# First tiles of a dense graph build laid out as pairs, and the counts evicted source part outermost

## The edit

The first planes are cut into two pairs of tiles, each laid out as a more's plane is: the columns of one tile are 2 elements apart, those of the stationary key one hots 4. The one hots and the products of a unit are still one VectorE operation each, now of 6 rows of 250 elements where there were 3 of 500. `firsts` gets the matching order (pair, field, tile), for which the ScalarE copy of two fields becomes two copies; the table `iota4` is not made any more. In the eviction of the counts the loops are turned: the high part of the source is outermost and the ten destinations of the block innermost, in place of the reverse; the same elements go to the same places.

```diff
 HOTS = QUAD * 3 * LO
+WEIGHTS = QUAD * 3 * WCOLS
+def products_of(pairs):
+    return pairs * HOTS + QUAD * (P - LO)
...
-        firsts = NORM_full[:, 0:6 * FIRSTS // 2].bitcast(BF16).rearrange("p (k g) -> p k g", k=6)
+        firsts = NORM_full[:, 0:6 * PAIRS * QUAD // 2].bitcast(BF16).rearrange("p (w b k t) -> p w b k t", w=2, k=3, t=QUAD)
+        firsts_at = firsts[:, :, 0:BLOCKS, :, :].rearrange("p w (a b) k t -> p b t w k a", b=BATCH)
...
-        def keys_view(plane, tiles):
-            return plane[:, 0:2 * P * tiles].rearrange("p (m j t) -> p t j m", j=2, t=tiles)
+        def keys_view(plane, h):
+            return plane[:, h * HOTS:h * HOTS + QUAD * 2 * P].rearrange("p (m j t) -> p t j m", j=2, t=QUAD)
...
-                fin(V.tensor_copy(iota4, iota_f.unsqueeze(2).to_broadcast([P, P, UNIT])))
...
-                def one_hots(plane, tiles, iota, keys):
-                    return V.tensor_tensor(plane[:, 0:3 * LO * tiles].rearrange("p (k n t) -> p k n t", k=3, t=tiles),
-                                           iota[:, 0:LO, :].unsqueeze(1).to_broadcast([P, 3, LO, tiles]),
-                                           keys.unsqueeze(2).to_broadcast([P, 3, LO, tiles]), ALU.is_equal)
+                def one_hots(plane, pairs, keys):
+                    return V.tensor_tensor(plane[:, 0:pairs * HOTS].rearrange("p (k n t) -> p k n t", n=LO, t=QUAD),
+                                           iota2[:, 0:LO, :].unsqueeze(1).to_broadcast([P, 3 * pairs, LO, QUAD]),
+                                           keys.unsqueeze(2).to_broadcast([P, 3 * pairs, LO, QUAD]), ALU.is_equal)
...
+                def products(plane, pairs, weights):
+                    low = plane[:, 0:pairs * HOTS].rearrange("p (h k n t) -> p h k n t", k=3, n=LO, t=QUAD)[:, :, 2, :, :]
+                    return V.tensor_tensor(plane[:, products_of(pairs):planes_of(pairs)].rearrange("p (h k n t) -> p h k n t", k=3, n=WCOLS, t=QUAD)[:, :, :, 0:LO, :],
+                                           low.unsqueeze(2).to_broadcast([P, pairs, 3, LO, QUAD]),
+                                           weights.rearrange("p (h k) t -> p h k t", k=3).unsqueeze(3).to_broadcast([P, pairs, 3, LO, QUAD]), ALU.mult)
...
-                C.activation(firsts[:, 2:4, 0:GROUPS].rearrange("p k (a q) -> p q k a", q=SPAN)[:, q, :, :], got[:, 1:3, :], ACT.Copy).then_inc(firsts_copied, 1)
+                to = firsts_at[:, q // QUAD, q % QUAD, :, :, :]
+                C.activation(to[:, 0, 2, :], got[:, 1, :], ACT.Copy)
+                C.activation(to[:, 1, 0, :], got[:, 2, :], ACT.Copy).then_inc(firsts_copied, 1)
...
-                    C.activation(counts_out[slot][0:LO, :, d:d + QUAD * GROUP].rearrange("p h (g d) -> p g d h", g=QUAD), both[:, :, 0:KEYS].rearrange("p g (d h) -> p g d h", h=HI), ACT.Copy).then_inc(block_copied, 1)
+                    C.activation(counts_out[slot][0:LO, :, d:d + QUAD * GROUP].rearrange("p h (g d) -> p h g d", g=QUAD), both[:, :, 0:KEYS].rearrange("p g (d h) -> p h g d", h=HI), ACT.Copy).then_inc(block_copied, 1)
...
-                def weights_of(plane, tiles, t, bank):
+                def weights_of(plane, pairs, h, t, bank):
                     for j in range(2):
                         for k in range(3):
-                            first = products_of(tiles) + k * tiles * WCOLS
-                            to, past = KEYS + 1 + j * LO, first + tiles * LO
+                            first = products_of(pairs) + h * WEIGHTS + k * QUAD * WCOLS
+                            to, past = KEYS + 1 + j * LO, first + QUAD * LO
```

More of the change, by code:

```diff
@@ L40, with planes_of @@
 TABLE = BATCH + 1 + SPAN
-def products_of(tiles):
-    return tiles * (3 * LO + P - LO)
-def planes_of(tiles):
-    return products_of(tiles) + tiles * 3 * WCOLS
 HOTS = QUAD * 3 * LO
-PRODUCTS = products_of(QUAD)
-PLANES = planes_of(QUAD)
+WEIGHTS = QUAD * 3 * WCOLS
+def products_of(pairs):
+    return pairs * HOTS + QUAD * (P - LO)
+def planes_of(pairs):
+    return products_of(pairs) + pairs * WEIGHTS
 KCOLS = COLS + 2 * QUAD
-FIRSTS = UNITS * UNIT
+PAIRS = UNITS * UNIT // QUAD
 RECORD = 3
@@ L934, in products @@
-                def products(plane, tiles, weights):
-                    return V.tensor_tensor(plane[:, products_of(tiles):planes_of(tiles)].rearrange("p (k n t) -> p k n t", k=3, t=tiles)[:, :, 0:LO, :],
-                                           plane[:, 2 * LO * tiles:3 * LO * tiles].rearrange("p (n t) -> p n t", t=tiles).unsqueeze(1).to_broadcast([P, 3, LO, tiles]),
-                                           weights.unsqueeze(2).to_broadcast([P, 3, LO, tiles]), ALU.mult)
+                for pairs, planes in ((UNIT // QUAD, first_planes), (1, more_planes)):
+                    V.memset(planes[:, :, products_of(pairs):planes_of(pairs)].rearrange("p s (k n) -> p s k n", n=QUAD * WCOLS)[:, :, :, QUAD * LO:QUAD * WCOLS], 1.0)
+                    V.memset(planes[:, :, pairs * HOTS:products_of(pairs)], 0.0)
@@ L1645, in build_dense, with counts_of @@
             def build_dense():
-                def counts_of(plane, tiles, t, bank, begins):
-                    T.matmul(banks[:, bank, 0:KEYS], lows_view(plane, tiles)[:, t, :], hots_view(plane, tiles)[:, t, :], start=begins, stop=False, skip_group_check=True)
-                def weights_of(plane, tiles, t, bank):
+                def counts_of(plane, h, t, bank, begins):
+                    T.matmul(banks[:, bank, 0:KEYS], lows_view(plane, h)[:, t, :], hots_view(plane, h)[:, t, :], start=begins, stop=False, skip_group_check=True)
+                def weights_of(plane, pairs, h, t, bank):
                     for j in range(2):
                         for k in range(3):
-                            first = products_of(tiles) + k * tiles * WCOLS
-                            to, past = KEYS + 1 + j * LO, first + tiles * LO
+                            first = products_of(pairs) + h * WEIGHTS + k * QUAD * WCOLS
+                            to, past = KEYS + 1 + j * LO, first + QUAD * LO
                             low, high = (int(j == 0), int(j == 1)) if k == 2 else (0, 0)
-                            last = T.matmul(banks[:, bank, to - low:to + LO + high], keys_view(plane, tiles)[:, t, j, :],
-                                            plane[:, first - tiles * low:past + tiles * high].rearrange("p (n t) -> p t n", t=tiles)[:, t, :],
+                            last = T.matmul(banks[:, bank, to - low:to + LO + high], keys_view(plane, h)[:, t, j, :],
+                                            plane[:, first - QUAD * low:past + QUAD * high].rearrange("p (n t) -> p t n", t=QUAD)[:, t, :],
                                             start=False, stop=False, skip_group_check=True)
@@ L1663, in more @@
                     for t in range(QUAD):
[L1664 removed]
+                        counts_of(plane, 0, t, bank + t, False)
                     pe.wait_ge(more_products, s + (1 + QRING))
                     for t in range(QUAD):
[L1667 removed]
+                        last = weights_of(plane, 1, 0, t, bank + t)
                     last.then_inc(more_used, 1)
@@ L1674, in unit @@
                         pe.wait_ge(block_copied, u * 2 + (h + 1))
-                        for t in range(QUAD * h, QUAD * h + QUAD):
-                            counts_of(plane, UNIT, t, UNIT * v + t, True)
+                        for t in range(QUAD):
+                            counts_of(plane, h, t, UNIT * v + QUAD * h + t, True)
                     pe.wait_ge(first_products, u + 1)
                     for h in range(blocks):
-                        for t in range(QUAD * h, QUAD * h + QUAD):
-                            last = weights_of(plane, UNIT, t, UNIT * v + t)
+                        for t in range(QUAD):
+                            last = weights_of(plane, UNIT // QUAD, h, t, UNIT * v + QUAD * h + t)
                         last.then_inc(first_used, 1)
```

43 lines of the change are left out of this document (19 added, 24 removed).

## The program it belongs to

```python
x = _layernorm(x + _L0_gnn_ref(x, src, dst, ...))         # three times: segment_sum((x * norm)[src], dst)
x = _layernorm(x + _L1_gnn_ref(x, edge_index, ...))       # relu of an MLP per edge, summed by dst
x = _layernorm(x + _L2_gnn_ref(x, src, dst, edge_weight)) # twice: segment_sum(edge_weight * h[dst], src)
x = _layernorm(x + _L3_gnn_ref(x, edge_index, ...))       # segment_sum(h[src] * norm, dst) + self
```

## Baseline

| | |
|---|---|
| median of three runs | 7406.56 us |
| the profiled execution | 7393.93 us |
| its span | 7392.2 us |
| busy in the span: PE, PEld, DVE, ACT, POOL | 65%, 51%, 37%, 29%, 27% |
| PE busy, 40 slices of 185 us, tenths | 1888988876565669988555255555555556747665 |
| ACT busy, the same | 1145667788888850000000000000000000010010 |
| TensorE's granted clock, the same | 6999999876556569999555555555555558989977 |
| DMA busy, the same | 2012222333334339885522222222222228969755 |

### Its profile

The page is one execution under the profiler, slowest core; times in us unless marked ns, Lnnn a source line. Parts: engine busy times, 40 slices in busy tenths (PEclk is TensorE's granted clock), DMA queues, the critical chain, the costliest instruction groups (busy, mean ns, idle before and its releaser), DMA issues.

```text
span 7392.2 us, 124436 instructions
## 1 busy us (share of the span) xinstructions
PE 4838.3 (65%) x39288; PEld 3769.5 (51%) x39289; DVE 2713.2 (37%) x4429; ACT 2114.6 (29%) x2050; POOL 2003.2 (27%) x2919
## 2 busy tenths in 40 slices
PE   1888988876565669988255555555555556747665
PEld 0677777765454559988133333333333333323265
DVE  8766666543222221122233333333333331030133
ACT  1145667788888850000000000000000000010010
POOL 3332222111000000000365666666666650000000
PEclk6999999876556569999555555555555558989977
DMA  2012222333334339885522222222222228969755
GB/s 69 8 52 67 86 90 84 103 126 116 109 112 131 109 98 376 349 340 234 106 63 60 63 63 62 60 64 63 61 63 61 63 60 327 418 253 418 317 231 211
DMA packets 443175, 1061.60 MB, mean 144 GB/s; under 512 B 127013, under 2 KB 285543, under 8 KB 414216
## 3 DMA queue, kind: packets, MB, share of 16 engines
q1 hardware_dynamic: 390985, 1003.20, 37.9%
q0 software_dynamic: 52096, 57.38, 4.1%
HBM read 815.58 MB, written 244.81 MB: 143 GB/s over the span
## 4 chain that ended last, share of the span: by engine, by line
PE 28%; DVE 17%; another core or an unknown queue 17%; issue 12%; ACT 12%; DMA 8%; DVEq 3%; ACTq 2%; SPq 1%; POOLq 0%; POOL 0%
PE banks L1621 11%; PE banks L1655 8%; DMA T<-dense_w 8%; ACT T L1419 5%; ACT ACC L1419 4%; PE banks L1647 3%; PE banks L1706 2%; ACT WORK L1418 2%; DVE X L930 2%; DVE WORK L1044 2%; ACTq L391 2%; DVE WORK L1028 1%; PE banks L1593 1%; DVEq L391 1%
## 5 line engine op out<-in xcount | busy, mean ns | idle before, releaser
L694 POOL DMA_INDIRECT WORK<-table,idx x1568 | 1536.2, 980 | 1821.2 <-DVE idx L1050 870.8
L1655 PE MATMUL banks<-T 128*128 128x125 bf16 (+1 forms) x7500 | 951.7, 299 | 0.0
L1655 PEld LDWEIGHTS banks<-T 128*128 128x128 bf16 x7500 | 899.4, 145 | 77.6 <-DVE T L935 43.0
L1621 PE MATMUL banks<-WORK,T 125*128 125x192 bf16 (+1 forms) x10000 | 833.1, 247 | 63.2 <-DVE WORK L1094 63.2
L1621 PEld LDWEIGHTS banks<-WORK,T 125*128 125x128 bf16 (+1 forms) x10000 | 830.7, 99 | 65.4 <-issue 59.4
L1591 PE MATMUL banks<-WORK 128*128 128x128 bf16 x1568 | 428.9, 274 | 655.9 <-DVE WORK L1044 648.9
L1476 ACT ACTIVATE WORK<-WORK 128x512 bf16<-128x512 f32 x196 | 123.5, 630 | 2342.4 <-DVE WORK L1030 1285.7
L1419 ACT ACTIVATE T<-banks 125x500 bf16<-125x500 f32 x325 | 775.3, 2385 | 0.0
L1706 PE MATMUL banks<-T,WORK 125*64 125x391 f32 (+1 forms) x3200 | 573.6, 498 | 229.9 <-DMA T<-dense_w 188.6
L1647 PE MATMUL banks<-T 128*128 128x250 bf16 x1250 | 363.8, 401 | 543.5 <-ACT T L1419 239.3
L1419 ACT ACTIVATE ACC<-banks 125x500 bf16<-125x500 f32 x300 | 716.2, 2387 | 0.0
(11 more groups left out here) (369 smaller groups left out, 4882.5 us busy)
## 6 DMA issues: line engine op xcount, KB each, us to landing
T<-dense_c SPq DMA_DIRECT2D x200, 1562.5 KB, 8.3
T<-dense_w SPq DMA_DIRECT2D x200, 782.0 KB, 10.3
T<-dense_w SPq DMA_DIRECT2D x200, 780.5 KB, 10.4
dense_w<-WORK SPq DMA_DIRECT2D x125, 1093.8 KB
WORK<-rel_rows SPq DMA_DIRECT2D x197, 256.0 KB
WORK<-in_eaT SPq DMA_DIRECT2D x392, 128.0 KB
dense_c<-T SPq DMA_DIRECT2D x13, 3125.0 KB, 14.7
dense_c<-ACC SPq DMA_DIRECT2D x12, 3125.0 KB, 14.7
```

Of the source, the lines that this page charges most:

```text
L694: nc.gpsimd.indirect_dma_start(out=g_sb[:, u, c * D:(c + 1) * D], out_offset=None, in_=table, in_offset=bass.IndirectOffsetOnAxis(ap=idx[: ...
L1621: last = T.matmul(banks[0:cols, 2 * u + s, 0:3 * D], a_rows[:, u, h * WAYS + s * LO:h * WAYS + s * LO + cols], x123[:, h, :], start=h == 0 ...
L1655: last = T.matmul(banks[:, bank, to - low:to + LO + high], keys_view(plane, tiles)[:, t, j, :], plane[:, first - tiles * low:past + tiles ...
```

## A guess before measuring

ScalarE's counts eviction led the late stretch, TensorE was busiest early, both were high between; -55 - 114 - 481 + 1 = -649 from 7393.9 gives 6745, with 12.7 for the median 6758, say 6760 us; range 6630 to 6950.

## Measured

The changed kernel takes 6719.05 us (median of 8 runs, 6707.59 to 6727.66); the kernel before, run beside it, 7405.01 us (8 runs, 7394.88 to 7418.45). The profiled execution's span went from 7392.2 to 6711.8 us.

What follows compares the result with a forecast made beforehand.

Steps and rivals of the forecast that it cites:

- The eviction's price: ScalarE's counts eviction (L1419) of 500 columns: forecast 0.65 us against 2.39, with ends of 0.59 and 1.07.
- Late stretch: Dense build from 1627 us, 163 units: a batch of five blocks falls from 16.0 to 8.6 us, -481 us.
- TensorE near half clock: Late stretch: present pauses hold TensorE's clock there, so it needs 2.5 x 3.4 = 8.5 us per batch.
- ScalarE's own 7.4 us: Late stretch: ScalarE's time per batch, five blocks of 0.94 us plus a start of 2.7.
- Early stretch: Dense build up to 958 us, 59 units: paired weight loads save 1.13 us per unit, 67 us, less 12: -55.
- the 12 us taken back for a lower clock: Early stretch: with less for TensorE to do, some mores (extra tiles of a full block) run at half clock.
- Middle: Dense build between early and late stretches, 91 units: VectorE sets the pace, 555 us against 669, -114.
- The store of counts: Late stretch: a 3125 KB store once in five batches can hold ScalarE a few us; a little in the 8.6.
- Small edits: Firsts' copy as two operations, one table not made, one hots and products at unchanged counts: +1 us at most.

Runs made afterwards that it cites:

- runs_of_five: Changed kernel with the group outermost in the counts eviction, so bf16 is written in runs of five instead of ten: 6773.89 us, beside 7450.35 of the kernel before.
- act_loads_two_sets: Changed kernel with two register loads of five offsets at each ScalarE batch start, both sets used: 6930.67 us, 0.9301 of the kernel before.
- act_loads_early: Changed kernel with ScalarE's register loads for the next batch issued behind the fifth counts eviction: 6688.97 us, 0.9039 of the kernel before.
- pairs_only: Changed kernel with the old counts eviction put back, keeping the layout in pairs: 7292.68 us, 0.9793 of the kernel before.
- evict_only: Kernel before the change with only the new counts eviction line, old layout of the first tiles: 7035.62 us, 0.9447 of the kernel before.
- counts_in_parts: Changed kernel with each block's counts store issued in four parts behind the next block's first four batches' stores: 6765.34 us, 0.9086 of the kernel before.

## Review

### Why the prediction was right, and where not

- **The eviction's price was right.** 0.65 us was forecast and 0.61 measured. The chain of reasoning from three rows (narrow writes 4.4 ns each, rows of 64 at full rate, VectorE's stepped read free) held at both ends: runs_of_five put the cost on how the output is cut up. What exactly is paid for, the run or the 16 bytes that it touches, stays open. The Trainium skill (Advanced Engine Details and Errata, section Memory Cachelines) wants two consecutive elements of PSUM contiguous; for ScalarE's read here the trace does not bear that out, 0.607 us at 200 bytes' step against 0.588 side by side.
- **Late stretch: -481 forecast, -492 measured, 8.6 us per batch against 8.8; but the step that gave 8.6 failed.** It said "TensorE near half clock, since the present pauses hold it there", 2.5 units of 3.4 us. The clock is 0.89, 24 loads take 1.56 us, and TensorE is busy 384 of 553 us, 6.1 per batch. The largest single entry of the chain is the load in ScalarE's start, and the sum carried that start over as 2.7 us: it is 3.35 us on average now (2.67 before, by the same count, from a batch's last eviction to the next one's first). With 4.92 us from the first to the end of the last eviction when nothing waits, and 0.5 us of waits inside, that is 8.8. act_loads_two_sets shows that a longer start is paid for almost in full; act_loads_early shows that of 72 us taken off the starts only 22 come back. So ScalarE is the first of several bounds that lie close together, not the only one. Two errors cancelled: TensorE was set 2.4 us too high, and ScalarE's own 7.4 us, which the sum took to be covered by it, came to 8.8 with its waits. That the two numbers lie so close was luck.
- **Early stretch: -55 forecast, -81 measured**, the term that was mis-sized. The 24 loads save 1.30 us (2.79 to 1.49), not the 1.13 worked out from two mores: 59 x 1.30 = 77. And the 12 us taken back for a lower clock were not paid: the clock went from 0.95 to 0.97. The mechanism held: pairs_only has this gain and evict_only has none of it.
- **Middle: -114 forecast, -115 measured.** The reason given, that VectorE sets the pace, is about half of it. In the chain of that stretch (under the result) TensorE's products are 36%, VectorE's operations 30% and its queue some 15%. Moving VectorE's and TensorE's loads together took 18 us off with no operation less; how much of it is VectorE's was not separated. In the table's stretches the pairs alone give 60 and the eviction alone 49; together 125. So this number, too, is closer than its reason.
- **What the sum never weighed** is that the halves depend on each other. It credited the late stretch to the eviction alone, since it left TensorE near half clock and took the pairs to gain hardly anything there: 2.80 us for 24 loads, where 2.45 to 2.67 are measured, against 2.8 to 3.0 at the wide step. evict_only shows 353 us without the pairs; 111 more came with them.
- **The store of counts**, given "a little", cost nothing that counts_in_parts gave back.
- **Small edits.** The firsts' copies take 0.73 + 1.07 us in place of 1.28, 5 us in ten pairs; the build starts 1.4 us later (194.2 to 195.6), against the 1 us forecast.

### What to carry to other kernels

When an edit removes a bound, list what is next at the clock that the engine may reach, not only at the one it has: TensorE, freed from waiting, went from 0.61 to 0.89. Time the fixed start of a loop body as carefully as its operations, since it becomes the bound when they shrink, and test it both ways: doubled, with the doubled work used so that it stays in the program, and moved out of the way. Here the doubling cost 157 us and the moving gave 22. Halves of a change that relieve two engines in turn should be measured apart and together; here 2.1% and 5.5% made 9.3%.

### What the runs showed of the hardware

- A register load on ScalarE has no single price. Five offsets take 0.55 us where the first one's place in the table is a multiple of four (31 of 31 such loads in the kernel before) and 2.1 to 2.4 us elsewhere, but 1.12 us for most of the latter when they are issued behind the fifth eviction (act_loads_early); ten take 5.3 us and more; a second load of five right behind the first takes 3.05 us in the mean where the first takes 2.14. Why is not shown. The Trainium skill (Runtime: NRT & Kernel Launch, section Instruction fetch mechanics) puts the register loads that the runtime adds at some 200 ns per register, even in bulk. The loads here are the kernel's own, from SBUF, and by the register they run from 110 ns (0.55 us for five) over some 450 (2.2 us) to 540 (5.36 us for ten).
- Some loads of five take longer still. In the chain of the changed kernel's last 63 batches 17 pieces are of 2.0 to 2.4 us and 11 of 4.3 to 5.4; in that of the kernel before 28 are of 1.9 to 2.4 and 2 are longer. Loop returns make some of the long ones; the others come back at the same places of the loop body of twenty batches in each pass (the 7th, 13th and 17th batch of the body among them). What makes them stays open. They are part of why the mean start grew from 2.67 to 3.35 us.
- ScalarE's bf16 output is dear when it is cut up: 500 elements take 0.608 us in 50 runs of ten, 0.768 in 100 runs of five and 2.365 in 500 single ones.
- 24 weight loads at 16 bytes' step take 2.8 to 3.0 us at either clock: 2.79 in the earlier trace rows and 2.99 in evict_only at the full one, and in the kernel before 2.8 to 3.0 at the half one as well. At 8 bytes' step they take 1.49 and 1.56 us at the full clock, and 2.45 to 2.67 at the half one, as here in the changed kernel (timeline, then the window with its clock of 0.50):

```profile
1811.65 2.66 PEld L1659 LDWEIGHTS banks<-T 128*128 128x128 bf16 x24
...
1811.65:1814.31 2.66, 2.66 (x26) 2.59 (x25) 0.00 (x0) 2.49 (x6) 0.00 (x0) 0.50 0.00 2
```

So the wide step takes more time at the full clock than the narrow one at half of it.
